# Vision tower with eight experts: results gathered and summed by 128 tokens in their order, and the activation times up kept in its PSUM bank

## What was changed

Two things change.

*Results by 128 tokens.* After the experts a block is now 128 tokens in the order of the output, not 114 or 76: 10 blocks (`ROWS`), the last of 64. So there are 20 gathers, 20 additions and 10 stores where there were 24, 24 and 12, and each addition waits for its own gather. For this, rows and weights must lie by the new blocks. VectorE copies both as floats to `cols` (one column per choice, block and group) where it cast them to `posy_i`. After expert 0's tile TensorE transposes `cols` into bank 1 and VectorE copies that to `listed`. SP, ahead of the rows of expert 2, waits for `listed` and writes it by 12 small DMAs to `lists` in DRAM, token after token, with one more for the rest. After the rows of expert 2 it stores the 12 blocks of `H` to the output, and after those of expert 3 it reads `lists` back as rows of 128 and `H` back from the output in blocks of 128. After expert 4's tile TensorE transposes the rows read, and VectorE copies them to `from_row` (integers) and `weight`.

*The activation times up stays in PSUM.* `hid` is now the bank of the up product itself: VectorE writes it in place, and `hTh` and `hTl` read it from PSUM. The two SBUF buffers go. As the bank is read until `hTl` is made, the up product of m waits for `hTl` of m-2, where it waited for `hid` of m-2; `hid` no longer waits for `hTh` of m-2.

```diff
+ROWS = (TOKENS + P - 1) // P
+QK = 2 * 2
...
+    lists = nc.dram_tensor("lists", (QK, ROWS * P), F32, kind="Internal").ap()
...
-        hid = [sb(f"hid{i}", [P, TILE]) for i in range(2)]
+        hid = [b[:, 0:TILE] for b in bank[2:4]]
...
+            def write_lists():
+                sp.wait_ge(s_listed, 1)
+                for qk in range(QK):
+                    of_token = lists[qk, 0:TOKENS].rearrange("(g t) -> g t", g=GROUPS)
+                    for s in range(NSUB):
+                        r = (qk * NSUB + s) * GROUPS
+                        sp.dma_start(of_token[:, AT[s]:AT[s] + NS[s]], listed[r:r + GROUPS, 0:NS[s]]
+                                     ).then_inc(s_lists, 16)
+                sp.dma_start(lists[:, TOKENS:], zero[0:QK, 0:ROWS * P - TOKENS]).then_inc(s_lists, 16)
+            def keep_rows():
+                for b in range(BLOCKS):
...
+                    sp.dma_start(outd[t0:t0 + n, :], H[0:n, b, :]).then_inc(s_kept, 16)
+            def read_again():
+                sp.wait_ge(s_lists, 16 * (QK * NSUB + 1))
+                sp.dma_start(lines[:], lists.rearrange("q (c p) -> (q c) p", p=P)).then_inc(s_lines, 16)
+                sp.wait_ge(s_kept, 16 * BLOCKS)
+                whole = TOKENS // P
+                sp.dma_start(H[:, 0:whole, :], outd[0:whole * P, :].rearrange("(c p) e -> p c e", p=P)
+                             ).then_inc(s_again, 16)
+                sp.dma_start(H[0:TOKENS - whole * P, whole, :], outd[whole * P:TOKENS, :]).then_inc(s_again, 16)
...
                 with sp.Fori(at[e], at[e + 1]) as j:
                     load_rows(j, first_row(e, at, j))
+                if e == 1:
+                    write_lists()
+                if e == 2:
+                    keep_rows()
+                if e == 3:
+                    read_again()
...
-                for b in range(BLOCKS):
-                    n, s = NS[b % NSUB], b % NSUB
+                for c in range(ROWS):
+                    n = min(P, TOKENS - c * P)
                     pool.indirect_dma_start(
-                        out=gath[k][0:n, b, :], out_offset=None, in_=Xs,
-                        in_offset=bass.IndirectOffsetOnAxis(ap=posy_i[0:n, b // NSUB, k, s:s + 1], axis=0)
-                    ).then_inc(s_gath[k][b if k else b // NSUB], 16)
+                        out=gath[k][0:n, c, :], out_offset=None, in_=Xs,
+                        in_offset=bass.IndirectOffsetOnAxis(ap=from_row[0:n, k, c:c + 1], axis=0)
+                    ).then_inc(s_gath[k][c], 16)
...
-                    pe.wait_ge(s_hid, 4 * j + m + 1)
+                    pe.wait_ge(s_hTlo, 4 * j + m + 1)
                     gate_or_up(bank[2 + m % 2], Wph[k], Wpl[k], m, s_u)
...
+                if e == 0:
+                    pe.wait_ge(s_cols, 2)
+                    pe.transpose(bank[1][0:QK * BLOCKS, 0:BM], cols[0:BM, :], ident[0:BM, 0:BM]
+                                 ).then_inc(s_turned, 1)
+                if e == 4:
+                    pe.wait_ge(s_lines, 16)
+                    pe.wait_ge(s_listed, 1)
+                    pe.transpose(bank[1][:, 0:QK * ROWS], lines[:], ident[0:QK * ROWS, 0:QK * ROWS]
+                                 ).then_inc(s_turned, 1)
...
-                dve.wait_ge(s_hThi, 4 * j + m + 1)
                 c = (EXPERTS + e) * MK + m
-                dve.scalar_tensor_tensor(out=hid[m % 2][:], in0=bank[2 + m % 2][:, 0:TILE], scalar=bcols[:, c:c + 1],
+                dve.scalar_tensor_tensor(out=hid[m % 2], in0=hid[m % 2], scalar=bcols[:, c:c + 1],
                                          in1=gact[m % 2][:], op0=ALU.add, op1=ALU.mult).then_inc(s_hid, 1)
...
+                if e == 0:
+                    dve.wait_ge(s_turned, 1)
+                    dve.tensor_copy(listed[:], bank[1][0:QK * BLOCKS, 0:BM]).then_inc(s_listed, 1)
+                if e == 4:
+                    dve.wait_ge(s_turned, 2)
+                    dve.tensor_copy(from_row[:].rearrange("p k c -> p (k c)"), bank[1][:, 0:2 * ROWS]
+                                    ).then_inc(s_posy, 1)
+                    dve.tensor_copy(weight[:].rearrange("p k c -> p (k c)"),
+                                    bank[1][:, 2 * ROWS:4 * ROWS]).then_inc(s_posy, 1)
```

More of the change, by code:

```diff
@@ L120, in vit_tower @@
         wst = sb("wst", [P, GROUPS + 1, 2, NSUB])
-        posy_i = sb("posy_i", [P, GROUPS, 2, NSUB], U32)
+        cols = sb("cols", [P, QK * BLOCKS])
+        listed = sb("listed", [QK * BLOCKS, BM])
+        lines = sb("lines", [QK * ROWS, P])
+        from_row = sb("from_row", [P, 2, ROWS], U32)
+        weight = sb("weight", [P, 2, ROWS])
         cnt = sb("cnt", [P, EXPERTS])
@@ L212, in vit_tower @@
         s_yst = sem("s_yst")
-        s_gath = [[sem(f"s_gath{k}_{i}") for i in range(n)] for k, n in enumerate((GROUPS, BLOCKS))]
+        s_gath = [[sem(f"s_gath{k}_{i}") for i in range(ROWS)] for k in range(2)]
+        s_cols = sem("s_cols")
+        s_turned = sem("s_turned")
+        s_listed = sem("s_listed")
+        s_lists = sem("s_lists")
+        s_lines = sem("s_lines")
+        s_kept = sem("s_kept")
+        s_again = sem("s_again")
         s_out = sem("s_out")
@@ L871, in hidden_hi @@
                 act.wait_ge(s_hid, 4 * j + m + 3)
-                act.activation(hTh[:, m, :], hid[m % 2][:], ACT.Copy).then_inc(s_hThi, 1)
+                act.activation(hTh[:, m, :], hid[m % 2], ACT.Copy).then_inc(s_hThi, 1)
             def tile(j, e, row):
@@ L1453, in _ @@
             choose(GROUPS, 5)
[L1454 to L1455 removed]
+            for q, of in enumerate((posf, wst)):
+                dve.tensor_copy(cols[0:BM, q * 2 * BLOCKS:(q + 1) * 2 * BLOCKS].rearrange("p (k s g) -> p k s g", k=2, s=NSUB),
+                                of[0:BM, 1:].rearrange("p g k s -> p k s g")).then_inc(s_cols, 1)
             dve.wait_ge(s_btp, 1)
@@ L1478, in hidden_lo @@
                 dve.wait_ge(s_hThi, 4 * j + m + 3)
-                dve.tensor_tensor(hTl[:, m, :], hid[m % 2][:], hTh[:, m, :].bitcast(F32), ALU.subtract).then_inc(s_hTlo, 1)
+                dve.tensor_tensor(hTl[:, m, :], hid[m % 2], hTh[:, m, :].bitcast(F32), ALU.subtract).then_inc(s_hTlo, 1)
             def add_bo(j, e):
@@ L1502, in _ @@
                     tile(j, e)
+                if e == 0:
[7 more added lines that the diff above has]
+                                    bank[1][:, 2 * ROWS:4 * ROWS]).then_inc(s_posy, 1)
                 if e + 2 < EXPERTS:
                     out_hi(e + 2)
+            dve.wait_ge(s_again, 32)
+            dve.wait_ge(s_posy, 2)
             for k in range(2):
[L1506 to L1511, removed]
-                        dve.wait_ge(s_add, b + 1)
-                    dve.scalar_tensor_tensor(out=H[0:n, b, :], in0=gath[k][0:n, b, :],
-                                             scalar=wst[0:n, g + 1, k, s:s + 1], in1=H[0:n, b, :],
-                                             op0=ALU.mult, op1=ALU.add).then_inc(s_add, 1)
+                for c in range(ROWS):
+                    n = min(P, TOKENS - c * P)
+                    dve.wait_ge(s_gath[k][c], 16)
+                    if k == 1:
+                        dve.wait_ge(s_add, c + 1)
+                    dve.scalar_tensor_tensor(out=H[0:n, c, :], in0=gath[k][0:n, c, :], scalar=weight[0:n, k, c:c + 1],
+                                             in1=H[0:n, c, :], op0=ALU.mult, op1=ALU.add).then_inc(s_add, 1)
 _INS = ['x', 'cls_tok', 'L0_tok_W', 'L0_tok_b', 'L0_tok_class_token', 'L0_tok_pos_emb', 'L0_attn_w_q',
```

22 lines of the change are left out of this document (14 added, 8 removed).

## What the kernel has to compute

```python
h = tokens(x) + pos                                    # (32, 38, 256)
h = h + attention(layernorm(h)) @ w_u + b_u
r = layernorm(h)
probs = softmax(r @ W_router)                          # 8 experts
top2, idx = top_k(probs, 2);  top2 = top2 / (sum(top2) + 1e-8)
for each expert e:                                     # gate, up: 256 -> 512; out: 512 -> 256
    hidden = silu(r @ W_gate[e] + b_gate[e]) * (r @ W_up[e] + b_up[e])
    y[e] = hidden @ W_out[e] + b_out[e]
h = h + sum over the two chosen e of weight * y[e]
```

## Where the time went without the edit

| | us |
|---|---|
| median of 3 runs | 511.72 |
| lowest, highest | 511.43, 513.33 |
| the profiled execution, its time | 515.74 |
| the profiled execution, span from first to last instruction | 513.7 |

### Profiler output for the unedited kernel

How to read it: one execution, slowest core, us unless ns; L and a number is a source line. 1 busy time by engine, 2 the same in 40 slices (tenths; PEclk the granted TensorE clock), 3 DMA queues, 4 the chain that set the end, 5 groups by cost and what they waited for, 6 DMA issues and landing times.

```text
span 513.7 us, 10068 instructions
## 1 busy us (share of the span) xinstructions
PE 427.3 (83%) x3145; PEld 390.7 (76%) x3145; DVE 267.5 (52%) x805; ACT 215.1 (42%) x556; POOL 166.4 (32%) x153
## 2 busy tenths in 40 slices
PE   2779999999999999999999988319999999989400
PEld 1768889988898988889978877309998988989400
DVE  3761565622766623747414665523566476665532
ACT  2365762436653436634246564102443434444100
POOL 3133051200042100222000547151454167552873
PEclk9979999999999999999999998657999999999855
DMA  7999820000210000013300100237155133312334
GB/s 184 365 367 369 289 89 6 3 1 0 69 49 0 0 0 0 18 31 106 139 1 1 51 3 2 82 89 268 63 186 184 61 138 124 119 53 72 96 102 116
DMA packets 36081, 50.03 MB, mean 97 GB/s; under 512 B 5284, under 2 KB 29189, under 8 KB 35906
## 3 DMA queue, kind: packets, MB, share of 16 engines
q1 hardware_dynamic: 23614, 29.85, 17.5%
q0 software_dynamic: 7824, 15.21, 9.6%
q10 hardware_dynamic: 4612, 4.59, 2.8%
HBM read 29.11 MB, written 20.48 MB: 97 GB/s over the span
## 4 chain that ended last, share of the span: by engine, by line
PE 50%; issue 20%; DVE 10%; ACT 7%; POOL 6%; DMA 4%; SPq 2%; ACTq 1%; DVEq 0%; POOLq 0%
PE bank L903 10%; PE bank L905 9%; PE bank L904 9%; PE bank L989 8%; PE bank L1013 5%; POOL raws L729 5%; PE bank L1000 3%; DVE hid L1474 3%; ACT hTh L872 2%; DMA X<-in_x_dram 2%; PE bank L984 2%; PE bank L1025 1%; ACT gact L867 1%; DVE ysb L1485 1%; ACT Wph L852 1%
## 5 line engine op out<-in xcount | busy, mean ns | idle before, releaser
L651 POOL DMA_INDIRECT Xs<-xn,pos_i x30 | 33.8, 1126 | 125.9 <-DVE pos_i L1283 118.3
L1369 DVE TENSOR_REDUCE rowmax<-bank 114x4 f32<-114x456 f32 (+1 forms) x48 | 27.6, 576 | 57.4 <-PE bank L989 55.4
L813 ACT ACTIVATE PP<-bank,nmax 114x114 f32<-114x114 f32 (+1 forms) x192 | 50.5, 356 | 7.6 <-DVE nmax L1373 7.6
L1479 DVE TENSOR_TENSOR hTl<-hid,hTh 128x384 fp32r<-128x384 f32 x36 | 38.2, 1061 | 21.3 <-ACT hTh L872 21.3
L989 PEld LDWEIGHTS bank<-KT,QT 64*114 64x114 f32 (+1 forms) x384 | 37.8, 165 | 10.7 <-issue 10.7
L989 PE MATMUL bank<-KT,QT 64*114 64x114 f32 (+1 forms) x384 | 45.8, 259 | 0.0
L1013 PE MATMUL bank<-V,PP 114*114 114x65 f32 (+1 forms) x384 | 41.7, 253 | 0.0
L668 POOL TENSOR_TENSOR Wgl<-raws,Wgh 128x1024 fp32r<-128x1024 f32 x8 | 19.2, 2395 | 63.2 <-ACT Wgh L852 58.6
L1013 PEld LDWEIGHTS bank<-V,PP 114*114 114x114 f32 (+1 forms) x384 | 39.4, 173 | 0.0
L872 ACT ACTIVATE hTh<-hid 128x384 fp32r<-128x384 f32 x36 | 18.9, 526 | 47.9 <-DVE hid L1474 47.9
L1474 DVE SCALAR_TENSOR_TENSOR hid<-bank,bcols,gact 128x384 f32<-128x384 f32 x36 | 22.1, 613 | 28.4 <-ACT gact L867 16.4
(11 more groups left out here) (192 smaller groups left out, 1274.1 us busy)
## 6 DMA issues: line engine op xcount, KB each, us to landing
Xs<-zero SPq DMA_DIRECT2D x1, 12288.0 KB, 40.2
X<-in_x_dram SPq DMA_DIRECT2D x24, 144.0 KB
xs<-Xs SPq DMA_DIRECT2D x9, 384.0 KB, 4.5
Xs<-ysb ACTq DMA_DIRECT2D x9, 384.0 KB, 3.5
raws<-in_L_ffn_W_gate_dram POOLq DMA_DIRECT2D x6, 512.0 KB, 5.1
raws<-in_L_ffn_W_up_dram POOLq DMA_DIRECT2D x6, 512.0 KB, 6.0
raws<-in_L_ffn_W_out_dram POOLq DMA_DIRECT2D x6, 512.0 KB, 6.8
QT<-in_L_attn_w_q_dram SPq DMA_DIRECT2D x1, 1024.0 KB, 8.4
```

The source lines that it names most:

```text
L651: pool.indirect_dma_start(out=Xs, out_offset=bass.IndirectOffsetOnAxis(ap=pos_i[0:NS[s], k, s:s + 1], axis=0), in_=xn2[0:NS[s], s, :], in_ ...
L813: ins = act.activation(Pr[0:n, r, h * n:(h + 1) * n], T.bank_of(("S", i))[0:n, h * n:(h + 1) * n], ACT.Exp, bias=nmax[0:n, r, h:h + 1], sc ...
L1369: dve.tensor_reduce(rowmax[0:n, r, :], T.bank_of(use)[0:n, 0:4 * n].rearrange("p (h k) -> p h k", h=4), AX.X, ALU.max).then_inc(s_rm, 1)
L1479: dve.tensor_tensor(hTl[:, m, :], hid[m % 2][:], hTh[:, m, :].bitcast(F32), ALU.subtract).then_inc(s_hTlo, 1)
```

## Measured

New time over old: 0.967, so faster.

| | before | changed |
|---|---|---|
| median, us | 512.53 (4 runs) | 495.84 (4 runs) |
| lowest, highest | 511.43, 513.52 | 494.69, 496.21 |
| profiled execution: time, span | 515.74, 513.7 | 495.77, 493.9 |

The ratio is 0.967, with a 95% interval of 0.964 to 0.970: 16.7 us faster. The forecast was 499.0 in a range of 495.5 to 504.0. The sign and the range held, the range by 0.3 us at its lower end; the gain was to be 12.7 us and is 4.0 more.

The account below looks back on a forecast made before the run. Six expert tiles were taken to lose 11.4 us to hTl held by GpSimd, and the tail to be bound by gather count. -8.0 - 5.7 + 0.8 + 0.2 = -12.7 us, from 511.72 to 499.0; range 495.5 to 504.0.

Parts of the forecast that it names:

- The PSUM part: Expert tiles: hTl reading hid from PSUM is no longer blocked; -11.4 + 3.0 + 0.4 = -8.0 us, bounds -9 and -6.5.
- The new wait: TensorE, up product of block 2 waiting for hTl of block 0: 0.5 us per tile, 3.0 us over six tiles.
- The gathers: Tail on GpSimd: 20 gathers instead of 24 save 4 x 1.455 = 5.8 us, -5.7 us after the wait.
- rival D: Tail: transfers of 128 and 64 rows land sooner, last landing and final store 0.5 us shorter each; 498.0 us, 12%.
- The wait ahead of the eleventh gather: Tail: the second ten gathers wait for the last tile's store, 18.8 against 18.7 us; costs 0.1 us, 0 to 0.8.
- The load for tile 2: SP's queue behind write_lists: issued at 368 to 369.2 us, TensorE stalls 0.8 us, bounds 0 and 2.6.
- take 12 x 0.27 to 12 x 0.37 us of SP: SP's queue: the 12 stores of keep_rows take this long and cost nothing, a whole tile (13 us) ahead of the next load.
- the lists: TensorE's transposes after experts 0 and 4: 0.1 us each, 0 to 0.45; +0.2 us in the sum.
- Rival A: Expert tiles: GpSimd's instruction blocks hTl whatever VectorE reads, and block 2's up product waits; +3.7 us, 515.4 us, 8%.
- B: SP's queue: small transfers take 0.7 us each or land late, the load arrives 5 to 6 us late; 505.5 us, 12%.
- C: Tail: 128 rows cost GpSimd in proportion, or the last store is slower; 2 to 3 us back, 501.5 us, 10%.
- E: Expert tiles: hid or hTl so slow in PSUM that the new stall eats the gain; 507.0 us, 5%.

Follow-up runs that it names:

- short_subtractions: The kernel before, with GpSimd subtracting only 16 of 1024 weight columns for experts 2 to 7; a tile behind a conversion took 13.30 us.
- vector_casts: The changed kernel, with VectorE instead of ScalarE making the high part of the up weights of experts 2 to 7; 494.70 us, ratio 0.9615 to the kernel before.
- kept_twice: The changed kernel, with SP storing each of the 12 blocks of H a second time to a spare place; 508.56 us in one run.
- row_counts: The changed kernel, its ten first-choice gathers given ten different row counts from 16 to 128; GpSimd took 0.89 to 2.36 us per gather.
- order_alone: The changed kernel with keep_rows and write_lists changing places in SP's queue, nothing else; 497.51 us, ratio 0.967 to the kernel before.
- casts_and_order: The changed kernel with VectorE converting the up weights and keep_rows and write_lists changing places in SP's queue; 493.83 us, ratio 0.9605 to the kernel before.

## Looking back

### Why the prediction was right, and where it was not

*The PSUM part: right in mechanism, over-sized.* It said -8.0 us, the trace gives -6.7 and the part alone -7.1. hTl at 0.56 us and no blocking held for all 36. hid in PSUM at 625 ns instead of 613 stayed within its bounds. The new wait was foreseen at its place, ahead of the up product of block 2, at 0.5 us a tile; it costs 0.65 on average, as short_subtractions shows by its absence. The difference in the tile shown: hTl of block 0 ends 6.2 us after the first addition of b_out, where the working had 6.1, and the bank is wanted 0.06 sooner. The rest is the yardstick: the 13.22 us of an undisturbed tile were 0.07 too short, as said at short_subtractions, so less than 11.4 us was lost to begin with.

*The gathers: right that their count bounds the tail, wrong in what one costs.* The step that failed is "4 x 1.455 = 5.8 us off GpSimd's chain, if 128 rows cost it what 114 do, as 76 do", with its bound that a gain below 1.12 us is excluded by the gathers of 76 rows. Both rows from which it was drawn have a row count that divides badly (6 and 4), and so they agreed for a reason that the new count does not share. The gather costs 0.95 us. That is some 4 us more from the same 20 gathers, less 0.66 of wait. That the range held owes something to luck: its lower end was made for rival D at its best, not for a cheaper gather, which the working excluded.

*Rival D was the right rival, given too little.* It had 12% and 1 us for landing and store. Landing and store gave 0.5 and 0.9 us; but the larger part of what the row count changed was GpSimd's own time, which the rival left out. By the traces the tiles gave 6.7 us where the sum had 7.0 (-8.0, +0.8 and +0.2), and the tail 10.8 where it had 5.7: the miss is the tail's. Its 5.1 us are the price of the gather (4.0), landing and store (1.4) and the first gather's start (0.3), less 0.6 of the wait ahead of the eleventh.

*The wait ahead of the eleventh gather: in its bounds by luck.* It was given 0.1 us, up to 0.8, and is 0.66. Both sides of the tie were wrong by about 2 us, the same way. The first ten gathers and the pauses between them take 12.8 us (462.71 to 474.27 + 0.92 + 0.30) and not 15.0. That alone would have made the wait over 2 us. But the last tile's store, issued 13.28 us after the one before (459.29 and 472.57), has landed after 2.8 us and not 4.4, and releases GpSimd 0.8 us later and not 1.15. The 4.4 came from one store; in the trace before the last two took 2.6 and 4.4 us, and what sets it was not tested. From here on the tail is one store and ten gathers long, and a faster first half of the gathers gives nothing.

*SP's queue: two errors, of different weight.* The load for tile 2 went out when the working said, but landed in 3.0 us and not in the median 4.5, just as TensorE wanted it: 0 instead of +0.8, within the bounds. vector_casts, where TensorE comes sooner, shows that wait at 0.45 us. The step "take 12 x 0.27 to 12 x 0.37 us of SP" was wrong by a factor of three: these stores held the queue for 12.8 us. The +0.8 for the load and +0.2 for the lists came to nothing and so hid most of the 1.3 us that the PSUM part fell short. The long hold of the queue cost nothing only because of a margin of 0.9 us that the working did not look at, and kept_twice shows what lies behind it.

*Rival A fell*: hTl from PSUM passes beside GpSimd's subtraction (380.43, beside the one from 380.25). The extra for a PSUM source that the Trainium skill has in "VectorE: DVE Perf Modes", section "The TRN2 errata", does not show either: 558 ns for a PSUM and an SBUF input, 0.56 us for two SBUF inputs.

*Rivals B, C and E did not occur.* The small transfers took 0.35 us each, 128 rows cost less than 114, and hid cost 0.625 us. What B described can be seen in kept_twice: a late load, and then a granted clock of 0.50.

*Two small sums of the working do not come out.* Rival B is 511.7 - 13.5 + 6 to 7 = 504.2 to 505.2 us, not 505.5, and 12% more on 18 gathers of 1.12 us is 2.4 us, not 2.1. Neither bears on the forecast.

### What to carry to other kernels

Where an indirect DMA's issue is on the path, choose a row count that divides by 16 before counting the DMAs: 24 gathers of 112 and 64 rows in place of 114 and 76 gave 5.0 us here, and the one gather of 113 rows took 2.36 us instead of 1.15. Where a VectorE instruction with two SBUF inputs runs beside GpSimd's reads, one operand left in PSUM freed it here, but the bank is then held for longer, and the next thing to look at is who writes that bank. A store that is off the path still holds its queue, 12.8 us for twelve here: ask for the load behind it how long it may be late.

### What was not expected

GpSimd's time for an indirect DMA goes by the divisor of its row count and hardly by the rows: 0.89 to 0.97 us from 16 to 128 rows where 16 divides, 1.15 at a divisor of 6, 1.14 at 4 and 2.36 at 1 (row_counts, one gather each). The six scatters of 114 and 76 rows that stand between routing and the first tile are issued 1.42 us apart in both kernels; whether they can be made cheaper in the same way was not tried.

SP's stores of 114 and 76 rows cost 0.25 to 0.37 us each to issue in the tail of the kernel before, but 12 in a row, beside the loads of weights, were 1.07 us apart on average and the longest issue was 2.61 us; a load of 384 KB behind them took 11.4 us to land. With the same stores put elsewhere (order_alone, casts_and_order) the queue was held as long, 13.4 and 13.7 us, but the load for tile 4 landed in 3.3 and 3.4. What makes such stores slow to issue stays open; 12 in a row with a row count that 16 divides were not tried.

ScalarE's hTh, read from PSUM, takes 492 ns where it took 526 from SBUF.
